# Padding writes split over three engines, more matmuls of ones before the expert stage, and a separate PSUM bank for the last tile

## The edit

SyncE still writes experts 0 to 2. ScalarE writes experts 3 and 4, without a hardware loop. GpSimd writes experts 5 to 7 as indirect DMAs, by a table of row numbers (`ppos`) that one more VectorE operation makes. SyncE waits for both before it loads tile 3. The two groups of four matmuls of ones before the expert stage become groups of eight, and two more stand behind the first tile's transposes. The last tile's second layer goes to bank 0 and does not wait for VectorE.

```diff
-        WARM = (10, 7, 4, 4, 10, 4, 10, 34, 4)
+        WARM = (10, 7, 4, 4, 10, 4, 10, 34, 8)
@@
         PAD_FIRST = 3
+        PAD_ACT = 5
+        def y_bank(t):
+            return ps[6 + t % 2] if t < NT - 1 else ps[t % 2]
@@ SyncE, load_rows
                 elif t == PAD_FIRST:
-                    sp.wait_ge(padded, 16 * (NE - PAD_FIRST + 1))
+                    sp.wait_ge(padded, 16 * (PAD_ACT - PAD_FIRST + 1))
+                    sp.wait_ge(pool_padded, 16 * (NE - PAD_ACT))
@@ GpSimd, behind the last scatter
+            pool.wait_ge(pads_ok, 2)
+            for e in range(PAD_ACT, NE):
+                pool.indirect_dma_start(rowbuf[:, :], bass.IndirectOffsetOnAxis(ppos[:, e:e + 1], 0),
+                                        pad_rows[:, :], None).then_inc(pool_padded, 16)
@@ ScalarE
-            with act.Fori(PAD_FIRST, NE) as e:
-                r = act.value_load(ptab[0:1, bass.ds(e, 1)], min_val=0, max_val=NE * CAP)
+            for e in range(PAD_FIRST, PAD_ACT):
+                r = act.value_load(ptab[0:1, e:e + 1], min_val=0, max_val=NE * CAP)
                 act.dma_start(rowbuf[bass.ds(r, P), :], pad_rows[:, :]).then_inc(padded, 16)
@@ TensorE, fbody
                     for k in range(DK):
                         turned(0, k)
+                    keep_warm(2)
                     load_pack(2)
@@
-                    wait(pe, f_yo, s - 4 - 1)
+                    if s - 4 < NT - 1:
+                        wait(pe, f_yo, s - 4 - 1)
@@
-                        wide = (ps[6 + par][:, :], hh[:, par, c, :], 2 * D)
-                        narrow = (ps[6 + par][:, 0:D], hl[:, par, c, :], D)
+                        y = y_bank(t)
+                        wide = (y[:, :], hh[:, par, c, :], 2 * D)
+                        narrow = (y[:, 0:D], hl[:, par, c, :], D)
@@ VectorE
             dve.tensor_copy(ptab[:, :], RP).then_inc(pads_ok, 1)
+            dve.tensor_scalar(ppos[:, :], RP, lane[:, 0:1], None, ALU.add).then_inc(pads_ok, 1)
@@
-                    y = ps[6 + t % 2]
+                    y = y_bank(t)
```

More of the change, by code:

```diff
@@ L160, in gated_cross_attention_then_routed_ffn @@
         rtab = sb("rtab", [P, NT], I32)
+        ppos = sb("ppos", [P, NE], I32)
         ptab = sb("ptab", [P, NE], I32)
@@ L280, in gated_cross_attention_then_routed_ffn @@
         padded = sem("padded")
+        pool_padded = sem("pool_padded")
         ld_b2 = sem("ld_b2")
```

## The computation

```python
# x: (2, 1024, 256); 16 heads of 64; 77 context keys; 8 experts, 256 -> 1024 -> 256
x = x + tanh(g_xattn) * xattn(layernorm(x), ctx, ctx, indicators, Wq, Wk, Wv, Wo)
h = layernorm(x)
scores = h @ wr + br                    # (tokens, 8)
e = argmax(scores)                      # one expert for each token
y = gelu(h @ w1[e] + b1[e]) @ w2[e] + b2[e]
out = x + tanh(g_ffn) * y
```

## Where the time went without the edit

| what | value |
|---|---|
| time, median of 3 | 348.74 us (348.51 to 349.19) |
| profiled execution, its own time | 348.69 us |
| span of the profile | 347.0 us |
| TensorE busy | 320.5 us, 92% |
| VectorE busy | 259.5 us, 75% |
| ScalarE busy | 217.2 us, 63% |
| GpSimd busy | 155.7 us, 45% |
| mean granted clock of TensorE | 0.979 of 2.4 GHz |
| chain that ended last | TensorE 69%, ScalarE 9%, VectorE 9%, DMA 3% |

### One profiled run, no edit

One profiled execution on the slowest core, in us unless ns is written; L12 is line 12 of the kernel. 1 busy time (PEld: TensorE's weight loads), 2 busy tenths in 40 slices (PEclk: granted clock), 3 DMA queues, 4 the chain that ended last, 5 costly groups with the idle time before them and its releaser, 6 DMA issues.

```text
span 347.0 us, 9327 instructions
## 1 busy us (share of the span) xinstructions
PE 320.5 (92%) x2915; PEld 257.2 (74%) x2915; DVE 259.5 (75%) x725; ACT 217.2 (63%) x851; POOL 155.7 (45%) x139
## 2 busy tenths in 40 slices
PE   3999999899999999999999759999999999999990
PEld 3898766677778888887887548777778888878850
DVE  2699753788989999988986628899995755757451
ACT  1368478998888999999951127868644444444420
POOL 8153021333544544444443202457874746556452
PEclk9999999899999999999999969999999999999997
DMA  5960150224232341514153454666434343433200
GB/s 180 362 234 1 31 213 0 81 77 135 65 121 71 113 127 58 160 40 153 31 184 126 136 132 145 191 223 186 152 108 159 128 161 115 153 115 127 83 12 0
DMA packets 26675, 42.40 MB, mean 122 GB/s; under 512 B 2985, under 2 KB 20997, under 8 KB 26501
## 3 DMA queue, kind: packets, MB, share of 16 engines
q1 hardware_dynamic: 20805, 34.69, 29.8%
q0 software_dynamic: 1872, 4.23, 3.5%
q10 hardware_dynamic: 3952, 2.89, 2.9%
HBM read 29.56 MB, written 6.34 MB: 103 GB/s over the span
## 4 chain that ended last, share of the span: by engine, by line
PE 69%; ACT 9%; DVE 9%; DMA 3%; issue 3%; ACTq 2%; POOL 2%; SPq 1%; DVEq 0%; POOLq 0%
PE ps L968 19%; PE ps L983 17%; PE ps L834 11%; PE ps L865 10%; ACT WALL L680 6%; PE ps L825 4%; DMA WALL<-in_x_dram 3%; PE ps L804 2%; PE ps L816 2%; DVE bst L1057 2%; ACT WALL L403 2%; PE ps L935 1%; ACTq L710 1%; ACT pth L664 1%; DVE WALL L1031 1%
## 5 line engine op out<-in xcount | busy, mean ns | idle before, releaser
L680 ACT ACTIVATE WALL<-ps,nb 128x77 f32<-128x77 f32 x256 | 78.9, 361 | 13.7 <-DVE nb L1169 13.7
L968 PE MATMUL ps<-fxh,WALL 128*128 128x128 f16 x528 | 82.2, 224 | 3.1 <-DVE fxl L1303 3.0
L734 ACT ACTIVATE hid<-ps,b1c 128x128 f32<-128x128 f32 x184 | 52.2, 372 | 48.4 <-PE ps L968 48.4
L600 POOL TENSOR_TENSOR hl<-hid,hh 128x1024 f16<-128x1024 f32 x22 | 46.7, 2124 | 60.7 <-DVE hh L1324 60.7
L983 PE MATMUL ps<-WALL,hh 128*128 x184 | 69.1, 380 | 0.8 <-DVE yo L1294 0.8
L583 POOL TENSOR_TENSOR WALL<-WALL,rz 128x1232 f32<-128x1232 f32 x16 | 36.0, 2248 | 68.2 <-DVE rz L1200 68.2
L680 ACT ACTIVATION_READ_ACCUMULATOR WALL<-ps,nb 128x1 f32 x256 | 62.1, 243 | 0.0
L968 PEld LDWEIGHTS ps<-fxh,WALL 128*128 x528 | 49.7, 100 | 12.6 <-issue 5.7
L983 PE MATMUL ps<-WALL,hl 128*128 x184 | 49.9, 273 | 0.0
L865 PE MATMUL ps<-WALL,xth 128*128 128x462 f16 (+1 forms) x192 | 48.5, 336 | 0.4 <-ACT WALL L680 0.4
L834 PE MATMUL ps<-vwh,pth 128*128 128x256 f16 x160 | 44.1, 276 | 0.0
(11 more groups left out here) (147 smaller groups left out, 677.7 us busy)
## 6 DMA issues: line engine op xcount, KB each, us to landing
stage<-in_L_ffn_w_dram SPq DMA_DIRECT2D x16, 1024.0 KB, 5.5
w1c<-WALL SPq DMA_DIRECT2D x13, 512.0 KB, 3.0
rr<-rowbuf SPq DMA_DIRECT2D x23, 130.0 KB, 2.1
WALL<-in_x_dram SPq DMA_DIRECT2D x4, 512.0 KB, 10.8
xr<-in_x_dram ACTq DMA_DIRECT2D x16, 128.0 KB, 2.1
WALL<-in_L_xattn_Wq_dram SPq DMA_DIRECT2D x1, 1024.0 KB, 9.7
WALL<-in_L_xattn_Wv_dram SPq DMA_DIRECT2D x1, 1024.0 KB, 10.8
WALL<-in_L_xattn_Wo_dram SPq DMA_DIRECT2D x1, 1024.0 KB, 12.4
```

What stands on the lines that cost most here:

```text
L600: pool.tensor_tensor(hl[:, par, :, :], hid[:, par, :, :], hh[:, par, :, :], ALU.subtract).then_inc(f_hl, 1)
L680: ins = act.activation(probs[:, par, h * KEYS:(h + 1) * KEYS], S[g][:, (h - h0) * KEYS:(h - h0 + 1) * KEYS], ACT.Exp, bias=nb[:, h:h + 1], ...
L734: ins = act.activation(hid[:, par, cc, :], ps[2 + 2 * par + g][:, c * P:(c + 1) * P], ACT.Gelu, bias=b1c[:, bass.ds(e * FC + cc, 1)], scal ...
L968: ins = pe.matmul(dst, w, r[:, par, k, :], start=(k == 0 and i == 0), stop=(k == DK - 1 and i == 2))
```

## Timing with the edit

Run time stayed within half a per cent, down by 0.48%.

| | before | with the change |
|---|---|---|
| time, median | 348.74 us (348.42 to 349.19, 5 runs) | 347.18 us (346.38 to 347.59, 5 runs) |
| ratio to before | | 0.9952, 95% interval 0.9939 to 0.9965 |
| profiled execution, its own time | 348.69 us | 347.21 us |
| its span | 347.0 us | 345.5 us |
| mean granted clock | 0.979 | 0.993 |

The change is faster by 1.6 us (0.5%). 4.3 us were forecast.

The account below looks back on a forecast made before the run. The prediction took a chain to bound the table head and expert stage, with TensorE nearly full after it. Savings of 1.6 + 2.2 + 0.8 = 4.6 us, less 0.2 for colliding transfers, gave 344.4 us, range 343.0 to 347.0.

Parts of the forecast that it names:

- The bank: Before the last tile's second layer: TensorE's 0.78 us idle for VectorE's read of the shared bank goes, 0.8 us saved.
- The clock: Expert matmuls, 204.8 to 209.2 us: extra matmuls of ones keep 2.4 GHz, saving 2.2 us; chance two in three.
- The start of the expert stage: ScalarE's first copy: with two padding writes left it follows the transposes, the first product starting near 203.2, 1.6 us sooner.
- colliding transfers: Deduction from the summed savings for transfers getting in each other's way: 0.2 us.
- the forecast's time for a lost clock: Whole kernel if the clock falls all the same: 2.4 us of savings left, 346.3 us.
- The strongest way to be slower: Padding writes issued at once delay the first row load, or GpSimd's hold tile 3 and weight loads: 4 us, giving 350.

## Review

### Why the prediction was wrong

The change was forecast at 4.3 us faster (344.4 us) and was 1.6 us faster (347.18 us, ratio 0.9952 with an interval of 0.9939 to 0.9965). The main cause of what was gained is the last tile's own PSUM bank: alone it took the kernel to 347.59 us, 0.9969 of before (0.9955 to 0.9984), about 1.1 us. The split padding alone gave 0.35 us (348.45 us, 0.9990), where 1.6 were forecast. The main cause of what was missing is the step on the clock: 2.2 us were forecast for keeping it high, and with the matmuls of ones that keep it high taken back the kernel still took 347.36 us, 0.9965 of before.

**The bank (forecast 0.8 us): right.** Before, TensorE idled 0.78 us before the last second layer until VectorE had read the shared bank. Without that wait the stretch from the last first layer to the last second layer fell from 6.49 to 5.53 us in the change.

**The clock (forecast 2.2 us, with two chances in three): this step failed.** It said that more matmuls of ones would keep TensorE's clock high ahead of the expert stage, and that work at 1.2 GHz is time lost. The first half came true in the profiled run, where the granted clock stayed at 1.00 from 194 to 216 us. The second half was false. From the first product to the start of step 4, the first with second-layer work, it took 9.40 us in the kernel before, with some 4.4 us of it at half the clock, and 9.46 us in the change at the full clock. With the extra matmuls of ones taken back from the change the clock fell again, and it was 9.45 us and 347.36 us in all. By the ratios to before (0.9952 and 0.9965) these matmuls may be worth 0.45 us, or nothing, since the intervals overlap; they are not worth 2.2.

In these two steps TensorE has first-layer matmuls of 128 columns whose weight addresses come from a register (96 of them, and six transposes), and at the full clock they start 83 ns apart. At half the clock they took 107 ns each (three in 0.32 us), so TensorE fell behind its queue; when the clock was back it caught up at 56 ns each and then went on at 83. Fixed addresses in these two steps kept the spacing at about 56 ns, also long after the clock's return, which shows that the issue by TensorE's queue was the bound. They did not bring the time: step 4 started 0.6 us sooner, then its second layer waited for GpSimd's low part of the first tile's hidden layer, and step 6 was unmoved (21.11 us behind the first product; 21.08 to 21.20 us in all eight traces, with the clock high or low).

The low clock did cost something on that second chain. GpSimd's first subtraction started 7.55 to 7.71 us behind the first product in the six traces with the clock low, and 6.79 and 7.13 us in the two with it high. In the kernel before, GpSimd finished it at 214.65 us and the second layer started at 214.79, with nothing to spare; in the change at 213.16 and 214.20. So with register addresses the queue's bound hides that cost. With fixed addresses and the clock high together it might show as a gain, but no profiled run had both.

I had read a TensorE that is busy at half the clock as one that is bound by it. The trace of the kernel before had the answer: 20 matmuls met in one microsecond right behind the clock's return, and only three in 0.25 us from 211.6 us on, at the same full clock.

**The start of the expert stage (forecast 1.6 us less 0.2): right in what it removed, too large.** ScalarE's five padding writes did stand in front of its first copy, and with two writes left the copy followed the transposes 0.48 us from their start instead of 2.13 us: 1.65 us, as forecast. What I took off for colliding transfers, 0.2 us, was too little. In the five traces with the split and GpSimd's writes at once, tile 0's rows were in VectorE's hands 7.42 to 8.20 us behind the matmul that counts the experts, mean 7.81; in the two without the split 6.95 and 7.08. With GpSimd's three writes held back until tile 0 had landed, it was 7.07 us again. Those five took 2.81 to 3.49 us from the issue of that load to its first use, the other three 2.35 to 2.71 us. With the split alone the padding writes themselves took 2.9 to 4.2 us to land, against 2.3 to 2.4 us before. In the change the load is issued at 199.21 us, and the windows (the last but one number is the share of the 16 DMA engines) show them full before it and while it is under way:

```profile
198.00:199.00 1.00, 0.68 (x7) 0.36 (x4) 0.86 (x8) 0.00 (x0) 0.95 (x1) 1.00 1.08 350
199.00:200.00 1.00, 0.00 (x0) 0.00 (x0) 0.10 (x2) 0.00 (x0) 0.74 (x1) 1.00 0.94 308
200.00:201.00 1.00, 0.81 (x8) 0.73 (x9) 0.00 (x0) 0.00 (x0) 0.22 (x1) 1.00 0.94 147
```

The same three in the kernel before, where the load is issued at 198.53 us:

```profile
198.00:199.00 1.00, 0.08 (x1) 0.00 (x0) 0.33 (x3) 0.00 (x0) 0.00 (x0) 1.00 0.35 119
199.00:200.00 1.00, 0.57 (x4) 0.31 (x4) 0.00 (x0) 0.00 (x0) 0.00 (x0) 1.00 0.81 185
200.00:201.00 1.00, 0.65 (x5) 0.31 (x4) 0.00 (x0) 0.00 (x0) 0.00 (x0) 1.00 0.80 238
```

The Trainium skill says in "Trainium Kernel Development and Optimization", Key Constraints, that transfers issued from SyncE, ScalarE and GpSimd run on the same 16 DMA engines, so that several issuers save issue time only. These rows agree: ScalarE's issuing fell from 7.26 us for five writes to 1.50 us for two, and the landing got slower.

Of the split's 1.65 us, 0.8 us (7.81 less 7.0) went there in the mean. In the profiled run of the split alone the clock fell before the transposes and they took 0.69 instead of 0.44 us; its first product came 0.48 us sooner than before (10.17 and 10.65 us behind the counting matmul), close to the 0.35 us measured. The change's own trace, with 1.18 us, was luck: the mean of the five is 0.8 us. So the forecast's time for a lost clock, 346.3 us, was too low as well: it kept the full 1.6 us and left out even the 0.2 us for collisions.

**The strongest way to be slower** that was named (a late tile 3 or a delayed first load, 350 us) was right in its first part, a later first load, but with 0.8 us of delay in the mean where it had 4 us for the whole; tile 3 was not seen to be late in the change.

What stays open: the profiled run of before reached the counting matmul at 194.16 us and the other seven at 194.39 to 194.77 us, on code that the change does not touch. Whether that is chance was not tried. The worth of the extra matmuls of ones, 0.45 us by the ratios, is not separated from nothing by the intervals; with fixed addresses it was 0.8 us, also with overlapping intervals. Why TensorE idled 1.00 us ahead of step 4 with fixed addresses was not tried either.

### What to carry to other kernels

Before counting work at a low clock as lost, look at the spacing of the same matmuls at the high clock: if the queue spaces them wider than TensorE needs, as here (83 ns against 56), the low clock costs little as long as it comes back in time to catch up and nothing else waits for the delayed results. Spreading writes over more issuing engines moved them earlier here, into the way of the load that the next stage starts with; try issuing first what is waited for, then the rest. A wait right before the end is a good place to look: here 0.78 us of idle time removed there gave about 1.1 us.

### What the hardware showed

The spacing of matmuls of 128x128x128 in f16 at 2.4 GHz was 83 ns with weight addresses worked out from a register and 56 ns with fixed ones. Matmuls with register addresses also ran 56 ns apart for about two microseconds after a stretch at 1.2 GHz, while TensorE caught up with its queue.

Matmuls of ones do not hold the clock for sure: with all of them, the profiled runs of the change and of the kernel with GpSimd's padding late stayed at 1.00 from 194 to 210 us. The one with fixed addresses fell to 0.71 for 194 to 195 us, behind a microsecond in which TensorE had been busy for 0.30 us, and showed 0.54 for 196 to 198 us, when it was busy throughout.

VectorE's split of a weight piece (two inputs in SBUF) took 2.28 us beside an idle GpSimd, and longer the more it overlapped GpSimd's own subtraction. In the change:

```profile
207.28 2.28 DVE L416 SCALAR_TENSOR_TENSOR WALL<-stage,WALL 128x2048 f16<-128x2048 f32 x1
...
217.34 3.71 DVE L416 SCALAR_TENSOR_TENSOR WALL<-stage,WALL 128x2048 f16<-128x2048 f32 x1
```

The second overlapped a GpSimd subtraction of 216.76 to 218.90 us by 1.56 us and took 1.43 us more. It ended 2.15 us behind the subtraction, and in the kernel before, where the overlap was 0.76 us and the split took 2.91 us, again 2.15 us behind. The first three of GpSimd's subtractions started 5.73 to 5.75 us apart in the traces of before, of the change and of the fixed addresses, and the split's end moves with them. That this sets their pace is a reading of these rows, which no run tested. The Trainium skill states in "GPSIMD Engine Reference", Specifications, that GpSimd shares its SBUF interfaces with VectorE and contends with VectorE instructions that have two SBUF inputs; this trace agrees, with nearly no progress of VectorE during the overlap.
